# A macaron block on one core: the second FFN joins the attention's block, its first rows and weights are prepared in the last attention chunk

### What is the reference?

```python
x = L0_attn_x                                        # [2, 2048, 256] float32
x = x + 0.5 * ffn(layernorm(x), ...)                 # first FFN
x = x + attn(layernorm(x), Wp, bp, Wv, Wo)
x = x + 0.5 * ffn(layernorm(x), ...)                 # second FFN, the same weights

def attn(x, Wp, bp, Wv, Wo):                         # 8 heads, depth 5
    paths = sigmoid(x @ Wp + bp)
    agree = pq * pk + (1 - pq) * (1 - pk)
    sim = cumprod(agree, -1).sum(-1) / 5             # causal mask, then softmax
    return softmax(sim) @ (x @ Wv) @ Wo

def ffn(x, ...):                                     # x: 4096 tokens of 256
    a = layer_norm(x, nw, nb)
    moe = top1_experts(a)                            # 8 experts, 512 places each
    mlp = gelu(a @ res_inter_w + b) @ res_output_w + b2     # 256 -> 1024 -> 256
    coef = softmax(a @ res_coef)
    return mlp * coef[0] + moe * coef[1] + x
```

### What does the change do?

All three stages are one block; each engine goes from the attention's program to that of the second FFN without a common stop. POOL, SP and PE's router product of chunk 0 wait for the semaphore `added` instead. In the last attention chunk:

- SP loads half of `w1` behind the last transposes of queries, and `w2` when the early keys were read for the last time;
- PE turns chunk 0 of the second FFN behind steps 5 and 7 (4 transposes each), ACT scales the turned rows to `aT_all` one step later;
- ACT casts the four weight pieces behind the exponentials of steps 3, 9, 27 and 29, DVE takes their low parts and the parts of the rows in pairs 3, 4, 5, 14 and 15;
- statistics and norm of chunk 0 move from pairs 12 and 14 to 0 and 1.

Behind the last `ones`, PE starts with `up` 0 and `up` 1 of the second FFN; then come the last output projection's first half, `up` 2, its second half (into the bank of the denominators), and `down` 0. The SBUF layout of the second FFN and of the attention is arranged anew, so that what is prepared early lies where the attention has nothing left.

```diff
-    {11: ("output", 6, 0), 13: ("output", 6, 1)},
+    {5: ("next_turn", 0, 0), 7: ("next_turn", 0, 1), 11: ("output", 6, 0), 13: ("output", 6, 1)},
 ]
+NEXT_WEIGHTS = {3: 0, 9: 1, 27: 2, 29: 3}
...
-    {1: [("recip", 6, 1, 0)], 2: [("recip", 6, 1, 1)], 3: [("divide", 6, 1)], 5: [("add", 6, 0)], 6: [("add", 6, 1)],
-     9: [("recip", 7, 0, 0)], 10: [("recip", 7, 0, 1)], 11: [("divide", 7, 0)], 12: [("next_stats",)],
-     14: [("next_norm",)]},
+    {0: [("next_stats",)], 1: [("recip", 6, 1, 0), ("next_norm",)], 2: [("recip", 6, 1, 1)],
+     3: [("divide", 6, 1), ("next_weight", 0)], 4: [("next_x",)], 5: [("add", 6, 0), ("next_weight", 1)], 6: [("add", 6, 1)],
+     9: [("recip", 7, 0, 0)], 10: [("recip", 7, 0, 1)], 11: [("divide", 7, 0)], 14: [("next_weight", 2)],
+     15: [("next_weight", 3)]},
...
@@ Mlp.tensor_chunk
+            if beside and s == UP_BANKS and BEHIND_UP in beside:
+                beside[BEHIND_UP]()
...
@@ ffn_programs
+    if last_layer:
+        halves = [slice(0, NK // 2), slice(NK // 2, NK)]
+        pieces = [([w[:, :, cols[0]] for w in w1], mem["w1_first"][:]), ([w[:, :, cols[1]] for w in w1], raw1[:])]
+        pieces += [([w[:, half] for w in w2], raw2[:, half]) for half in halves]
...
     def gpsimd(pool):
+        if last_layer:
+            pool.wait_ge(added, 2 * NC)
...
+    def weight_hi(act, i):
+        parts, raw = pieces[i]
+        act.wait_ge(piece_in[i], 16)
+        nc.scalar.copy(parts[0], raw).then_inc(s["w_hid"], 1)
+
+    def weight_lo(dve, i):
+        parts, raw = pieces[i]
+        dve.wait_ge(s["w_hid"], i + 1)
+        nc.vector.tensor_tensor(parts[1], raw, parts[0], ALU.subtract).then_inc(s["w_split"], 1)
...
+        def route_behind_attention():
+
+            pe.wait_ge(added, 2 * NC)
+            route(0)
...
@@ attention_programs, sync
+        sp.wait_ge(s["combined"], NC)
+        early.load_w1(sp)
+        for hp in range(NP2):
+            sp.wait_ge(s_done[hp], NSTEP + last_step_of_tile(2 * TT - 1) + 1)
+        sp.wait_ge(s["divided"], (QC + 1) * NG2)
+        early.load_w2(sp)
...
@@ attention_programs, tensor
+        def next_turn(_, kd, bank):
+            pe.wait_ge(s["next_normed"], 1)
+            for t in range(TT):
+                i = nc.tensor.transpose(bank[:, t * P:(t + 1) * P], y[:, t, kd * P:(kd + 1) * P], mem["id32"][:])
...
-            for half, bank in enumerate((misc, S[0][:, 0, :])):
-                output(NC - 1, half, bank)
+            def last_output(half):
+                pe.wait_ge(s["added"], 2 * (NC - 1))
+                if half:
+                    pe.wait_ge(s["dd_ready"], NC * NG2)
+                output(NC - 1, half, (misc, dn)[half])
+
+            return {EARLY: lambda: last_output(0), BEHIND_UP: lambda: last_output(1)}
...
@@ attention_programs, scalar
+                if q - start_of(NC - 1) in NEXT_WEIGHTS:
+                    act.wait_ge(s["qT_done"], NC * TURNS)
+                    act.wait_ge(s["kT_done"], NC * TURNS)
+                    early.weight_hi(act, NEXT_WEIGHTS[q - start_of(NC - 1)])
```

More of the change, by code:

```diff
@@ L129, in first_ffn_and_attention @@
             begin = constant_programs(nc, ctx, sems, mem, ffn.mlp.down_ps[1], made, *constant_args)
+        added = sems.enter_context(nc.semaphore("a_added"))
         with ExitStack() as ctx:
-            attention = attention_programs(nc, ctx, sems, mem, ffn, *attention_args)
+            last = ffn_programs(nc, ctx, sems, mem, 1, *ffn_args, None, added)
+        with ExitStack() as ctx:
+            attention = attention_programs(nc, ctx, sems, mem, ffn, last, added, *attention_args)
             block = ctx.enter_context(nc.Block())
@@ L156, in _ @@
                 rest()
+                last.scalar(act)
             @block.tensor
@@ L424, in ffn_programs @@
     raw2 = flat[:, KD * INTER:KD * INTER + NK * D].rearrange("p (k n) -> p k n", k=NK)
[L426 to L430, removed]
+    if not last_layer:
+        y_all, ew1, ew2 = rows_and_rings()
     aT = sb("aT", [P, KD, CH])
@@ L769, in vector @@
             y_of(0)
[L771 to L778, removed]
+        beside_first = norms(0)
+        if last_layer:
+            beside_first[0] = beside + beside_first[0]
+            beside = None
+        else:
+            for i in range(len(pieces)):
+                weight_lo(dve, i)
+                if i == 0:
+                    dve.wait_ge(s["aT_all_ready"], 1)
+                    m.split_x_hi(dve, 0, rows_T(0))
+                    m.split_x_lo(dve, 0, rows_T(0))
+        mlp(0, beside_first)
         chain = [0]
@@ L962, in scalar @@
         load_table(nc, mem, act, ACT.Gelu_apprx_tanh)
-        for i, (parts, raw) in enumerate(pieces):
-            act.wait_ge(w_in[i], 16)
-            nc.scalar.copy(parts[0], raw).then_inc(s["w_hid"], 1)
+        for i in range(0 if last_layer else len(pieces)):
+            weight_hi(act, i)
             if i == 0:
-                if made is not None:
-                    act.wait_ge(made, 2)
+                act.wait_ge(made, 2)
                 aT_of(0)
@@ L1480, in ones @@
             last.then_inc(s["den_done"], 1)
-        do = dict(turn=turn, project=project, output=output)
+        do = dict(turn=turn, project=project, output=output, next_turn=next_turn)
         def rest():
@@ L1556, in exps, with next_aT_of @@
                                  ACT.Exp).then_inc(exp_done[hp], 1)
+        def next_aT_of(kd):
+            act.wait_ge(last.sems["turned"] if kd == KD - 1 else s["next_turned"], 1)
+            nc.scalar.activation(early.aT[:, kd, :], misc[:], ACT.Identity, bias=early.shift[kd],
+                                 scale=early.gain[kd]).then_inc(last.sems["aT_all_ready"] if kd == KD - 1
+                                                                else s["next_aT"], 1)
         def read_denominators(G):
@@ L1745, in rest @@
                     do[what](*args)
-            for half, bank in enumerate((misc, S[0][:, 0, :])):
+            for half in range(2):
                 recip(NC - 1, 1, half)
                 divide(NC - 1, 1, half)
-            for half, bank in enumerate((misc, S[0][:, 0, :])):
-                add(NC - 1, half, bank)
+            return [begin(add, NC - 1, half, bank) for half, bank in enumerate((misc, dn))]
         def begin(what, *args):
```

150 lines of the change are left out of this document (105 added, 45 removed).

### Where does the old version spend its time?

One profiled execution on the slowest core, in us unless ns is written; L12 is line 12 of the kernel. 1 busy time (PEld: TensorE's weight loads), 2 busy tenths in 40 slices (PEclk: granted clock), 3 DMA queues, 4 the chain that ended last, 5 costly groups with the idle time before them and its releaser, 6 DMA issues. The chain is left out here.

```text
span 1194.9 us, 31169 instructions
## 1 busy us (share of the span) xinstructions
PE 1164.5 (97%) x12509; PEld 879.9 (74%) x12509; DVE 883.2 (74%) x1927; ACT 685.7 (57%) x998; POOL 274.1 (23%) x322
## 2 busy tenths in 40 slices
PE   7999999999999999999999999979999999999998
PEld 6888899999989744444354443438888989998987
DVE  6867478888867886878779686667865459788774
ACT  5454455445444577787868778755554445545443
POOL 4651711121121000001100000015625501223322
PEclk9999999999999999999999999999999999999999
DMA  9703235344203544320544040016113415645522
GB/s 292 209 1 97 99 98 163 130 147 159 96 27 99 85 91 60 55 55 3 89 74 69 6 69 6 3 50 152 37 36 120 155 54 155 155 126 150 125 55 54
DMA packets 145002, 110.75 MB, mean 93 GB/s; under 512 B 73132, under 2 KB 132856, under 8 KB 144888
## 3 DMA queue, kind: packets, MB, share of 16 engines
q1 hardware_dynamic: 135672, 92.27, 29.9%
q0 software_dynamic: 9216, 16.85, 6.3%
HBM read 57.59 MB, written 34.73 MB: 77 GB/s over the span
## 5 line engine op out<-in xcount | busy, mean ns | idle before, releaser
L301 ACT ACTIVATE f_h<-f_up,vecT 128x512 f32<-128x512 f32 x256 | 176.5, 689 | 376.2 <-PE f_up L290 372.6
L1555 ACT ACTIVATE a_probs<-a_S 128x1024 f32<-128x1024 f32 (+3 forms) x320 | 272.8, 900 | 62.0 <-PE a_S L1450 30.1
L311 DVE TENSOR_TENSOR f_h_lo<-f_h,f_h_hi 128x512 fp32r<-128x512 f32 x256 | 176.3, 691 | 131.0 <-ACT f_h_hi L301 130.3
L1728 DVE TENSOR_TENSOR a_probs<-a_probs 128x2048 f32<-128x2048 f32 (+2 forms) x78 | 147.5, 1891 | 47.3 <-ACT a_probs L1555 43.9
L301 ACT ACTIVATE f_h_hi<-f_up,vecT 128x512 fp32r<-128x512 f32 x256 | 174.7, 682 | 0.0
L1467 PE MATMUL a_cx<-a_probs,a_V 128*32 128x512 f32 (+3 forms) x1280 | 147.7, 530 | 0.9 <-DVE a_heads L1713 0.6
L322 PE MATMUL f_down<-f_w_hi,f_h_hi 128*128 128x256 f32 x512 | 145.5, 284 | 0.7 <-DVE f_h_lo L311 0.7
L324 PE MATMUL f_down<-f_w_hi,f_h_lo 128*128 128x256 f32 x512 | 145.0, 283 | 0.0
L323 PE MATMUL f_down<-f_w_lo,f_h_hi 128*128 128x256 f32 x512 | 145.0, 283 | 0.0
L322 PE MATMUL f_down<-f_ew_hi,f_h_hi 128*128 128x256 f32 x512 | 143.6, 280 | 0.0
L323 PE MATMUL f_down<-f_ew_lo,f_h_hi 128*128 128x256 f32 x512 | 143.1, 280 | 0.0
(11 more groups left out here) (191 smaller groups left out, 2224.2 us busy)
## 6 DMA issues: line engine op xcount, KB each, us to landing
f_aT_all<-in_L_ffn_inter_w SPq DMA_DIRECT2D x32, 512.0 KB, 3.8
f_aT_all<-in_L_ffn_output_w SPq DMA_DIRECT2D x32, 512.0 KB, 4.7
slots_in<-f_zeros SPq DMA_DIRECT2D x16, 516.0 KB, 12.4
f_aT_all<-slots_in SPq DMA_DIRECT2D x16, 516.0 KB, 4.8
out<-x_all SPq DMA_DIRECT2D x9, 512.0 KB, 3.5
x_all<-in_L_attn_x SPq DMA_DIRECT2D x8, 512.0 KB, 9.1
moe_rows<-f_zeros SPq DMA_DIRECT2D x8, 512.0 KB, 8.6
a_moe<-moe_rows SPq DMA_DIRECT2D x6, 512.0 KB, 4.6
```

The costliest lines, as they stand in the source:

```text
L301: i = self.nc.scalar.activation(to, self.up_ps[k % UP_BANKS][:], ACT.Gelu_apprx_tanh, bias=bias)
L311: nc.vector.tensor_tensor(lo, h, hi, ALU.subtract).then_inc(self.h_split, 1)
L1555: nc.scalar.activation(probs[:, q % P_RING, hp * 2:hp * 2 + 2, lo:CH], S[hp][:, :, lo:CH], ACT.Exp).then_inc(exp_done[hp], 1)
L1728: v.tensor_tensor(total, total, probs[:, (q + 1) % P_RING, :, lo:CH], ALU.add).then_inc(s["summed"], 1)
```

### How fast was the old version?

| | us |
|---|---|
| median of 3 runs | 1197.05 |
| lowest, highest | 1196.56, 1197.09 |
| the profiled execution | 1196.67 |
| its span, first to last instruction | 1194.9 |
| PE busy | 1164.5 |
| DVE busy | 883.2 |
| ACT busy | 685.7 |
| POOL busy | 274.1 |

### What did the forecast say?

TensorE, busy 97% of the span, was taken to bound the kernel, with room at the seam between attention and second FFN. Terms -12.5 + 1.3 + 2.3 = -8.9, taken as -9.0, gave 1188.0 us; range 1185.3 to 1192.3.

### Did it help?

The kernel now needs 0.7% less time.

| | before | changed |
|---|---|---|
| median of the runs | 1196.8 us (1196.27 to 1197.09, 4 runs) | 1188.38 us (1187.31 to 1188.78, 4 runs) |
| span of the profiled run | 1194.9 us | 1186.8 us |

The ratio is 0.993, with a 95% interval of 0.9918 to 0.9943: the change saves 8.4 us, where 9.0 was forecast. The time of 1188.38 us stands beside the 1188.0 of the prediction.

The account below looks back on a forecast made before the run.

Parts of the forecast that it names:

- Seam: Between attention and second FFN: weights, first rows, transposes and block end leave, so statistics of chunk 1 start earlier; -12.5 us.
- Turns: Last attention chunk: eight transposes move onto PE, which has nothing to spare there; two turns cost +1.3 us.
- Casts: Last attention chunk: four weight casts between ACT's exponentials delay PE beyond the idle time; +2.3 us, bounds 0 and 3.8.
- DVE 0: Last attention chunk: DVE's low parts, parts of x and earlier statistics and norm are covered; 0, without that cover +1.
- DMA 0: Last attention chunk: loads of half of w1 and of w2 delay nothing; 0, at most 3 us if w1 shares bandwidth.
- Stays off the chain: Before the turn of chunk 2: PE's own work starts 0.8 us ahead of the statistics and does not decide.
- The rule on the clock: At the seam: short idle times between matmul groups can make the clock go down and up; by it, 1191.8 us.
- Rival B: At the seam: the clock still falls or a new wait stands there; 3.8 us back, 1191.8 us, chance 0.13.
- C: Last attention chunk: the attention hides the casts; gain 11.2 to 11.7, so 1185.3 to 1185.9 us, chance 0.14.
- D: Last attention chunk: the attention hides nothing, casts 3.8, DVE and queries late; 4 us less gain, 1192.0 us, chance 0.08.
- E: In chunk 0: earlier statistics are waited away because PE's own work is the longer chain; half the gain, 1192.5, chance 0.02.
- F: Behind step 27: ACT waits for a late w2 ahead of exponentials, kernel slower; 1199.5 us at 20 us load, chance 0.03.

### Why was the prediction right?

**Seam, -12.5 forecast, -12.2 measured.** PE goes straight into `up`, output half 0 starts 3.03 us behind the last sum (798.67 - 795.64) as before, and the clock stays at 1.00. An output takes 1.86 us from its start to the next product (800.53 - 798.67) and not 1.73, `up` 2 takes 1.59 and not 1.40, and the statistics follow 0.74 behind the outputs where 0.85 was taken: 9.08 against 8.75. Why an output beside `up` products takes 0.13 us longer than one beside scores was not tried.

**Turns, +1.3 forecast, +1.6 measured** (70.21 - 68.60, with the casts gone from the chunk; 1.7 by the steps with them). The price of 0.65 each was a little low by its own rows, which give 0.59 + 0.1 and so 1.4 for two. The four transposes take 0.59 us in the change as well (736.67 to 737.26), yet the step grows by 0.8, and by 0.78 with the move gone from it; what the other 0.1 to 0.2 is was not tried.

**Casts, +2.3 forecast, +1.8 measured.** Casts 0 and 1 cost 0.56 and 0.64, as the 0.65 of the prediction had it. The third cost 0.49 where 0.65 was taken, and the fourth nothing where half of that was: on the diagonal there is room for it. The rule that was used, a cast less the idle time met before PE's next use, held in the plain steps.

**DVE 0 and DMA 0** held. With the early casts gone from them, the steps around DVE's fullest pair have their old lengths (run with the casts at the outputs), and the chunk's first exponential does not come late: from the program's first `up` to it, 706.7 us (after) and 706.5 (before).

**The sum.** By the parts -12.2 + 1.6 + 1.8 = -8.8, and another 0.15 was gained between the last step's first exponential and the end of the last sum (2.51 to 2.36 us). The forecast was -8.9. The mechanism held, but two errors, 0.5 too much for the casts and 0.3 too little for the turns, lie on opposite sides, and that the sum is this close is luck. The last sum ends 795.64 - 791.10 = 4.5 us later, not 3.6: 1.0 of it comes from the program's start (its first `up` at 14.56 us instead of 13.53), which the kernel before shows too in its second profile. With this, 0.26 more up to the chunk's first exponential and 0.45 gained behind the statistics, -8.95 becomes the 8.1 us by which the two profiled spans differ.

**"Stays off the chain"** held: PE waits 1.24 us before the turn of chunk 2, and the statistics decide, since the run with both outputs early gained all of their 1.35 us.

**The rule on the clock** that spoke against the change (the Trainium skill, TensorE: Matmul & The Clock Gate, section "A second HAM failure mode: psum-queue depth-cycling") did not come true here: the granted clock was 1.00 from 780 to 830, also with a wait of 0.18 us between two outputs in the run with both early. Rival B is out. C, casts hidden by the attention, holds for the cast of step 29 and for those moved to the outputs, not for the early two. D is out with a growth of 3.4 us. E is out: the statistics are the longer path. F did not happen: `w2` was issued at 776.5 us and landed 5.1 later, and the first cast that needs it stood at 786.5; step 27, with that cast in it, grew by 0.94 us, the length of the cast.

### What carries over to other kernels?

In this kernel, work taken out of a gap cost, in its new place, what it exceeded the slack of its own engine there. So put it where that engine waits for another: a cast of 0.95 us cost 0.6 in steps where both engines were full and nothing beside an output projection, where the other engine was the bound; a turn, which is first that other engine's work and then this one's, gained next to nothing from the same move. When a gap is filled, look at the order of the filling next: one `up` product of 1.4 us between the two outputs cost 1.35 us.

### What did the hardware show that was not expected?

- **The same wait of PE does not always lower the clock.** Behind 3.03 us of waiting, two outputs took 2.66 + 2.99 us in one run of the kernel before, 3.64 + 3.20 in another, and 1.93 each, at a granted clock of 1.00, in the kernel with the outputs first. This accounts for 1.3 of the 2.7 us between the two profiles of the kernel before; the change itself has no such wait.
- **PE's first step up in speed comes at another time in each run, and the granted clock does not show it.** The same 8 transposes and the 16 matmuls behind them, at the start of the kernel before, in the first profile and then in the second:

```profile
9.99 1.11 PE L1008 MATMUL f_side<-id,f_y_all 128*128 128x128 f32 x8
10.94 1.06 PE L1054 MATMUL f_down<-id,ones 128*128 128x128 f16 x16
```
```profile
10.09 1.92 PE L1008 MATMUL f_side<-id,f_y_all 128*128 128x128 f32 x8
11.80 1.56 PE L1054 MATMUL f_down<-id,ones 128*128 128x128 f16 x16
```

The transposes start 0.11 us apart in the first and 0.21 in the second, the matmuls behind them 0.055 apart in the first and 0.107 in the second up to 12.8 us. So by its spacing PE was still at the lower of its two speeds (1.2 GHz) in the second: the step came at about 10.2 us in the first profile and 12.8 in the second. Yet the clock column (third from the end) says 1.00 in both:

```profile
10.00:11.00 1.00, 1.00 (x12) 0.99 (x11) 0.62 (x1) 0.00 (x0) 0.00 (x0) 1.00 1.10 396
```
```profile
10.00:11.00 1.00, 1.00 (x8) 1.00 (x7) 0.75 (x1) 0.00 (x0) 0.00 (x0) 1.00 1.10 393
```

What moves that step was not tried. With the 0.1 us of the later transfer it is worth 0.9 us of the whole kernel, about a tenth of what this change gives, so single profiles of two kernels should be compared from the program's first `up` on.
